# Eight tensor-scalar compares for one tensor-tensor compare, flag tiles with their own loads, and a later wait for source rows in the first product

### What is the reference?

```python
e_feat = concatenate([x[src], x[dst], edge_attr], axis=-1)   # 400000 x 96
h = relu(e_feat @ W1 + b1)                                   # 400000 x 64
v = h @ W2 + b2                                              # 400000 x 32
x_cand = segment_max(v, dst, num_segments=12500)
x = layernorm(x + maximum(x_cand, x))
```

### What does the change do?

The compare in make_hot becomes eight tensor-scalar compares, one for each of the LOW values, against a column of node_id; the tile low_id goes. The keep flags have semaphores of their own and are loaded once the first scan has freed them; the neg flags are issued on odd steps, once the second scan has freed them, and that scan waits for them. In lift, the wait for the transposed source rows moves behind the products with the attribute and destination tiles.

```diff
--- before.py
+++ after.py
@@ -1557,7 +1557,7 @@
     LOW_ORDER = (0, *range(2, LOW), 1)
     LOADED = ROWS - PICKED_LANES
     FIRST_PICKED = RING
-    KEY_STEPS, KEY_PARTS = 10, 6
+    KEY_STEPS, KEY_PARTS = 9, 6
     STEPS = -(-QUARTER // CHUNK)
     TURNS = STEPS // RING
     last_rows = QUARTER - (STEPS - 1) * CHUNK
@@ -1586,7 +1586,6 @@
     src_low = sb("src_low", [P, PICKS], f32)
     src_high = sb("src_high", [P, PICKS], f32)
     low_rows = sb("low_rows", [KEY_COLS, KEY_PARTS * P], f16)
-    low_id = sb("low_id", [P, LOW, 2], f16)
     low_row = sb("low_row", [P, RING, PICKED_LANES * P], f16)
     low_hot = sb("low_hot", [P, 2, LOW, PICKED_LANES * P], bf16)
     chosen = sb("chosen", [P, PICKED_LANES, FEAT, HIGH], f32)
@@ -1603,7 +1602,8 @@
     listed = sem("judge_sources_listed")
     gathered = [sem(f"judge_rows{u}_gathered") for u in range(RING)]
     loaded = [sem(f"judge_edges{u}_loaded") for u in range(RING)]
-    flagged = [sem(f"judge_flags{b}_loaded") for b in range(2)]
+    kept_loaded = [sem(f"judge_keep{b}_loaded") for b in range(2)]
+    neg_loaded = [sem(f"judge_neg{b}_loaded") for b in range(2)]
     src_turned, edges_turned, spaced, held = (sem(f"judge_{what}") for what in (
         "sources_turned", "edges_turned", "firsts_turned", "dst_held"))
     lifted, rectified, sent = (sem(f"judge_{what}") for what in ("hidden_multiplied", "hidden_rectified", "messages_multiplied"))
@@ -1744,23 +1744,28 @@
                 of_pair = bass.AP(of_pair.tensor, of_pair.offset, [[0, P], [1, PICKED_LANES * P]])
                 sp.dma_start(low_row[:, slot], of_pair).then_inc(loaded[u], 16)
 
-            def load_flags(it, b):
+            def load_flags(it, b, tile, of_edges, used, signal):
                 freed = awaited(sp, it * RING + (2 * b + 2 - RING))
                 sp.wait_ge(begun, 1)
-                await_count(sp, held, freed)
-                await_count(sp, topped, freed)
-                first = it * RING * CHUNK + 2 * b * CHUNK
-                for flags, kept in ((keep, D.keep), (neg, D.neg)):
-                    of_each = kept[stretch(first, (GROUPS - 1) * QUARTER + 2 * CHUNK)]
-                    of_each = bass.AP(of_each.tensor, of_each.offset, [[QUARTER, GROUPS], [0, FEAT], [1, 2 * CHUNK]])
-                    sp.dma_start(flags[:, 2 * b:2 * b + 2].rearrange("p s c -> p (s c)"), of_each).then_inc(flagged[b], 16)
+                await_count(sp, used, freed)
+                of_each = of_edges[stretch(it * RING * CHUNK + 2 * b * CHUNK, (GROUPS - 1) * QUARTER + 2 * CHUNK)]
+                of_each = bass.AP(of_each.tensor, of_each.offset, [[QUARTER, GROUPS], [0, FEAT], [1, 2 * CHUNK]])
+                sp.dma_start(tile[:, 2 * b:2 * b + 2].rearrange("p s c -> p (s c)"), of_each).then_inc(signal[b], 16)
+
+            def load_keep(it, b):
+                load_flags(it, b, keep, D.keep, held, kept_loaded)
+
+            def load_neg(it, b):
+                load_flags(it, b, neg, D.neg, topped, neg_loaded)
 
             def one(it, u):
                 load(it, u)
                 if brings_row(it, u):
                     load_row(it, u)
                 if u % 2 == 0:
-                    load_flags(it, u // 2)
+                    load_keep(it, u // 2)
+                if u % 2 and not (isinstance(it, int) and it * RING + u < 3):
+                    load_neg(*((it, 0) if u == 3 else (it - 1, 1)))
 
             sp.wait_ge(S.rows_placed, 16 * NH)
             sp.wait_ge(cuts_gathered, 16 * (GROUPS - 1))
@@ -1768,6 +1773,7 @@
                 sp.dma_start(D.inject[q * QUARTER:q * QUARTER + 1, :], cut_x[0:1, q, :]).then_inc(cuts_placed, 16)
             sp.wait_ge(cuts_placed, 16 * (GROUPS - 1))
             over_steps(sp, one)
+            load_neg(TURNS - 1, 1)
 
         @block.tensor
         def _(pe):
@@ -1776,8 +1782,9 @@
                 await_count(pe, rectified, here - 1)
                 pe.wait_ge(edges_turned, here + 1)
                 pe.wait_ge(held, here + 1)
-                pe.wait_ge(src_turned, here + 1)
                 for part, feat in ((2, attr_feat), (1, dst_feat), (0, src_feat)):
+                    if part == 0:
+                        pe.wait_ge(src_turned, here + 1)
                     for q in range(GROUPS):
                         last = nc.tensor.matmul(p_hid[rows_of_step(u), q], w1[rows_of_quarter(q), part], feat[rows_of_quarter(q), u % 2],
                                                 start=(part == 2), stop=(part == 0))
@@ -1844,7 +1851,7 @@
                 nc.vector.transpose(by_lane(attr_feat[:, u % 2]), attr_rows[:, u]).then_inc(edges_turned, 1)
                 await_count(dve, held, here)
                 nc.vector.transpose(by_lane(firsts[:]), dst_rows[:, u]).then_inc(spaced, 1)
-                dve.wait_ge(flagged[u // 2], it * 32 + 32)
+                dve.wait_ge(kept_loaded[u // 2], it * 16 + 16)
                 dve.wait_ge(spaced, here + 1)
                 nc.vector.tensor_tensor_scan(out=dst_feat[:, u % 2], data0=keep[:, u], data1=firsts[:],
                                              initial=dst_feat[:, 1 - u % 2, CHUNK - 1:],
@@ -1867,14 +1874,14 @@
                 nc.vector.tensor_reduce(src_rows[:, u, LOADED:ROWS, :], chosen[:], AX.X, ALU.add).then_inc(selected, 1)
 
             def make_hot(it, u):
-                many = PICKED_LANES * P // 2
-                nc.vector.tensor_tensor(low_hot[:, u % 2].rearrange("p k (e t) -> p k e t", t=2),
-                                        low_row[:, u].rearrange("p (e t) -> p e t", t=2).unsqueeze(1).to_broadcast([P, LOW, many, 2]),
-                                        low_id[:].unsqueeze(2).to_broadcast([P, LOW, many, 2]), ALU.is_equal).then_inc(hotted, 1)
+                for k in range(LOW):
+                    last = nc.vector.tensor_scalar(low_hot[:, u % 2, k, :], low_row[:, u], S.node_id[:, k:k + 1], None, ALU.is_equal)
+                last.then_inc(hotted, 1)
 
             def top(it, u):
                 here = it * RING + u
                 dve.wait_ge(sent, here + 1)
+                dve.wait_ge(neg_loaded[u // 2], it * 16 + 16)
                 await_count(dve, topped, here)
                 await_count(dve, back, here - 1)
                 nc.vector.tensor_tensor_scan(out=best[:, u % 2], data0=neg[:, u], data1=p_msg[:],
@@ -1906,7 +1913,6 @@
             link(nc.vector.tensor_copy(src_low[:], src_low_i[:].rearrange("p k l -> p (k l)")))
             link(nc.vector.tensor_scalar(src_high_i[:], numbers, 10, None, ALU.logical_shift_right))
             link(nc.vector.tensor_copy(src_high[:], src_high_i[:].rearrange("p k l -> p (k l)")))
-            link(nc.vector.tensor_copy(low_id[:], S.node_id[:, 0:LOW].unsqueeze(2).to_broadcast([P, LOW, 2])))
             x_part = [S.split[:, :, c, :] for c in range(SPLITS)]
             link(nc.vector.tensor_copy(x_part[0], S.x[:]))
             for c in SLICES:
```

### What does the profiler show before the change?

How to read it: one execution, slowest core, us unless ns; L and a number is a source line. 1 busy time by engine, 2 the same in 40 slices (tenths; PEclk the granted TensorE clock), 3 DMA queues, 4 the chain that set the end, 5 groups by cost and what they waited for, 6 DMA issues and landing times. The chain is left out here.

```text
span 11635.2 us, 296734 instructions
## 1 busy us (share of the span) xinstructions
PE 9339.7 (80%) x116348; PEld 7314.3 (63%) x116348; DVE 8396.3 (72%) x10166; ACT 5081.8 (44%) x9306; POOL 7155.9 (62%) x6749
## 2 busy tenths in 40 slices
PE   3666666666666655999996999999999993999999
PEld 3555655565556545999994444444444441999998
DVE  5777777777777766878785666666666665787878
ACT  2555555555555544666662111111111110666666
POOL 6777777777777762313277777777777776131313
PEclk8555555555555557999998999999999996999999
DMA  6333333333333336999994222222222221999998
GB/s 111 101 106 108 108 108 109 107 110 104 110 106 110 110 87 229 367 352 365 347 359 141 78 79 76 76 78 79 76 75 78 78 77 55 364 348 352 348 351 319
DMA packets 952476, 1961.25 MB, mean 169 GB/s; under 512 B 311655, under 2 KB 550205, under 8 KB 951989
## 3 DMA queue, kind: packets, MB, share of 16 engines
q1 hardware_dynamic: 591353, 1680.11, 39.2%
q0 software_dynamic: 217344, 176.00, 8.4%
q10 hardware_dynamic: 143676, 103.81, 2.9%
HBM read 1581.02 MB, written 381.53 MB: 169 GB/s over the span
## 5 line engine op out<-in xcount | busy, mean ns | idle before, releaser
L208 POOL DMA_INDIRECT edge_rows<-table,edge_list x3136 | 2989.8, 953 | 1038.4 <-issue 995.5
L1700 POOL DMA_INDIRECT judge_edges_src_rows<-table,judge_ring x2560 | 2690.1, 1051 | 780.1 <-issue 778.9
L759 PE MATMUL attend_and_count_counts<-attend_and_count_hot_hi,attend_and_count_hot_lo 128*128 128x98 bf16 x15680 | 1568.5, 279 | 1103.4 <-DVE attend_and_count_hot_lo L786 773.0
L1542 POOL DMA_INDIRECT x_sb<-slot_sums,last_slot x588 | 929.3, 1580 | 2413.1 <-DMA slot_sums<-propagate_norm_whole 1244.7
L1809 PE MATMUL judge_edges_p_pick<-split,judge_edges_low_hot 128*128 128x384 bf16 (+1 forms) x13824 | 2327.1, 330 | 7.3 <-DVE judge_edges_src_rows L1867 4.4
L759 PEld LDWEIGHTS attend_and_count_counts<-attend_and_count_hot_hi,attend_and_count_hot_lo 128*128 128x128 bf16 x15680 | 1204.9, 132 | 1469.1 <-issue 743.6
L1809 PEld LDWEIGHTS judge_edges_p_pick<-split,judge_edges_low_hot 128*128 128x128 bf16 x13824 | 1337.2, 98 | 1095.4 <-issue 124.6
L886 ACT CAST attend_and_count_stage<-attend_and_count_counts 128x392 uint8<-128x392 f32 x3920 | 1567.5, 517 | 158.7 <-PE attend_and_count_counts L759 158.4
L786 DVE TENSOR_TENSOR attend_and_count_hot_hi<-attend_and_count_p_ramp,attend_and_count_key_hi 128x3136 bf16<-128x3136 bf16 x490 | 872.3, 1780 | 855.3 <-ACT attend_and_count_key_lo L855 855.0
L1278 PE MATMUL propagate_norm_p_dense<-split,propagate_norm_part 128*128 128x96 bf16 x24304 | 1098.1, 207 | 214.4 <-ACT propagate_norm_part L1170 190.8
L1278 PE MATMUL propagate_mean_p_dense<-split,propagate_mean_part 128*128 128x96 bf16 x24304 | 1090.5, 207 | 213.2 <-ACT propagate_mean_part L1170 192.6
(11 more groups left out here) (300 smaller groups left out, 14002.8 us busy)
## 6 DMA issues: line engine op xcount, KB each, us to landing
propagate_mean_raw<-matrix SPq DMA_DIRECT2D x372, 1568.0 KB
propagate_norm_raw<-matrix SPq DMA_DIRECT2D x372, 1568.0 KB
matrix<-attend_and_count_stage SPq DMA_DIRECT2D x245, 784.0 KB
scan<-attend_and_count_out SPq DMA_DIRECT2D x196, 272.0 KB
edge_rows<-table,edge_list POOLq DMA_INDIRECT x3136
inject<-attend_and_count_zeros SPq DMA_DIRECT2D x49, 1024.0 KB
judge_edges_dst_rows<-inject SPq DMA_DIRECT2D x195, 256.0 KB
judge_edges_attr_rows<-in_edge_attr_dram SPq DMA_DIRECT2D x195, 256.0 KB
```

Source lines behind the costliest of these rows:

```text
L208: nc.gpsimd.indirect_dma_start(out=S.edge_rows[:, u, g, j, :], out_offset=None, in_=D.table0[:, :], in_offset=rows_of(S.edge_list[:, u, g, ...
L759: last = nc.tensor.matmul(counts[:, bank, NH * k:NH * k + NH], hot_lo[:, u, slot, :], hot_hi[:, u, slot, :], start=True, stop=True)
L1542: nc.gpsimd.indirect_dma_start(out=S.x[:, h, :], out_offset=None, in_=D.slot_sums[0:j * BLOCK, :], in_offset=rows_of(S.last_slot[:, h:h + ...
L1700: nc.gpsimd.indirect_dma_start(out=src_rows[:, u, lane, :], out_offset=None, in_=D.table2[:, :], in_offset=rows_of(ring[:, u, lane:lane + ...
```

### How fast was the old version?

| what | value |
|---|---|
| time, median of 3 runs | 11665.94 us (11652.18 to 11671.17) |
| profiled execution, its own time | 11637.21 us |
| its span | 11635.2 us |
| PE busy | 9339.7 us (80%) |
| VectorE (DVE) busy | 8396.3 us (72%) |
| ScalarE (ACT) busy | 5081.8 us (44%) |
| GpSimd (POOL) busy | 7155.9 us (62%) |

### Did it help?

Run time went down by 1.5%.

The changed kernel takes 11486.97 us (median of 4 runs, 11476.05 to 11511.2) against 11662.92 us before: ratio 0.9853, 95% interval 0.9834 to 0.9871, or 176 us less. The prediction was 11,545 us with a range of 11,470 to 11,620.

The account below looks back on a forecast made before the run. GpSimd's gathers were taken to bound the edge stage; the shorter compares were to save 120 us (between 60 and 150), the flags and later wait zero, giving 11,545 us, range 11,470 to 11,620.

Parts of the forecast that it names:

- GpSimd sets the pace: Edge stage, 196 steps of 17.6 us: GpSimd's gathers, busy 2,016 us plus 584 us of issue in 2,600, wait for nobody.
- The compare holds gathers up: One-hot compare of 1.71 us on VectorE: a gather starting under it takes 1.80 us instead of 0.94; about 0.9 us a step.
- The size of that term: Edge stage: gain from replacing the long compare by eight short ones, forecast at 120 us, nearer the slip-in case.
- waits out all eight: Case in which a gather must wait for all eight new compares: about 0.3 us a step gained, 60 us over 192 steps.
- slips in between: Case in which a gather gets in between two of the new compares: about 0.8 us a step gained, 150 us.
- The flags and the later wait counted as zero: Flags loaded apart, ending a 7 us wait in every other step, and PE's earlier start: off GpSimd's path, zero gain.
- The way to the other side: New compares at 0.5 us each hold gathers for all 4 us, over 2 us a step more: about 12,060 us; slower 0.04.

### Why was the prediction right, and where two of its steps missed?

**GpSimd sets the pace: right.** The prediction read this from gathers whose busy time and issue time together filled the stretch. After the change they fill it again (1988.9 + 612.5 us in the 2,600 us from 6800 to 9400), and the stage's gathers lost 153 us, all of it in their own busy time (2690.1 to 2536.9 us), with the gather count unchanged.

**The compare holds gathers up: right, and the main cause.** The prediction put about 0.9 us a step on it. Before, gathers that started under the 1.72 us tensor-tensor compare lost 1.04 us a step; in the changed kernel, under eight tensor-scalar compares, they lose 0.07. Those 0.97 us times 192 steps are 186 us; the scan takes 0.16 us a step more than before (0.52 instead of 0.36), 31 us back, which leaves the 153 us by which the gathers got shorter. With the old compare put back and all the rest of the change kept, the kernel took 11673.6 us, the time of before (ratio 1.0003); with the new compares alone it took 11539.0 us. So the compares are the main cause of the 176 us: without them the rest of the change gains nothing, and alone they give three quarters of it. The Trainium skill, "SBUF — State Buffer", section "Who interferes with whom", states that an instruction of VectorE with two inputs in SBUF contends with a GpSimd instruction that reads SBUF, that one in a two-port mode contends with GpSimd in general, and that who comes first blocks the other; the rows of this case agree for the long tensor-tensor compare (a gather of 2.49 us under it instead of 0.94) and for the scan with both inputs in SBUF (1.5).

**The size of that term: 120 us were forecast, the gain was 176.** The prediction took a value between "waits out all eight" (60 us) and "slips in between" (150 us). The gather slips in between, nearly free of cost: 111 of the 112 late gathers from 6800 to 9400 us waited only for the one short compare under which they started, about 0.1 us each. The term, put at 0.6 us a step, measured 0.97. (The 16.8 us a step that the prediction expected of GpSimd go with 150 us; with 120 us it is 17.0. Measured were 16.83.) The length was mis-sized too: eight compares were put at 1.4 us, of which 0.07 for the start of each, and take 2.0; the start of a further one is some 0.14 us. That did no harm, as VectorE has slack and a gather gets in at the boundaries between short instructions. Length and kind of the compare were tried apart. One tensor-scalar compare of 3072 elements takes VectorE only 1.0 us, and the kernel takes 11536.5 us, 50 more than with eight that take 2.0. Eight tensor-tensor compares of 384 elements take 2.2 us, and the kernel takes 11586.1: there 59 of 202 late gathers missed the first boundary and waited for further compares, up to all eight. So both count, that the instructions are short and that they are tensor-scalar. Why a boundary between two tensor-tensor compares is missed so often stays open. Per element a tensor-scalar is the faster (3072 in 0.98 us against 1.72), so by an estimate from those two its data takes at most 0.12 of the 0.24 us from one short compare to the next, and that of a tensor-tensor 0.21 of 0.26; the time lost by gathers, 0.07 and 0.48 us a step, goes the same way, but the rows show no idle time between the short compares, and what frees the gather there was not measured. The Trainium skill, "VectorE: DVE Perf Modes", section "The perf-mode tier table (the rule you actually need)", has tensor-scalar on bf16 data in SBUF in a mode of twice the rate of tensor-tensor's (693 against 1224 ns for 2048 elements); 0.98 against 1.72 us here, on f16 data, is the same proportion.

**The flags and the later wait counted as zero: missed.** The prediction put both parts at nothing, since neither is on GpSimd's path. Without the new compares they are worth nothing, as forecast. But the compares alone gave 131 us, not 176. With them GpSimd needs 16.7 us a step, and VectorE and TensorE, held up by flags that come 7 us late in every other step, needed 17.1 (34.2 us for a held and an unheld step). They fell behind until the four buffers of source rows were full, GpSimd then had to wait (37.8 us in all), and the next stage started 59.5 us after the last gather instead of 18.3. The prediction compared GpSimd's step with the 15.8 us of a step of TensorE that is not held up; it did not ask what the mean of a held and an unheld step would be under the faster GpSimd, which is what these two parts are worth. The new compares with the flags loaded apart took 11493.2 us, the new compares with the later wait 11497.0, so about 45 of the 176 us (176 less 131) need one of them, and the second adds no more than a few microseconds. Only the early flags take the limit away: with them GpSimd waits for nobody. With the later wait in their place the flags still set the pace, at 16.87 us a step where GpSimd needs 16.6, and the next stage starts 56.2 us after the last gather; that this comes to the same time is luck.

**The way to the other side** (compares of 0.5 us each that hold gathers throughout) did not come: they follow each other at 0.24 us and cost the gathers 0.07 us a step.

### What carries over to other kernels?

Where GpSimd issues the gathers that set the pace, look at the length of each gather against the shortest ones, and at what VectorE was doing when the long ones started; cutting a long VectorE instruction into short ones can be worth more than making it faster, even if VectorE then works longer. It depends on the kind of the short ones too, so both have to be measured. A wait that costs nothing under the present limit has to be weighed against the limit after the change, as the mean over all steps, the held ones too. And when the parts of a change are tried apart, one that is worth nothing alone can still carry a quarter of the gain together with another, and two variants of the same time can have different limits: which engine waits for which tells them apart.

### What did the runs show of the hardware?

- A gather that starts while VectorE runs a tensor-tensor compare with both inputs in SBUF ends 0.82 us after the compare has ended, instead of 0.94 us after its own start (147 of 147 in the kernel before, up to 2.5 us long); behind the scan with both inputs in SBUF it is 0.75 us. A single tensor-scalar of 3072 16-bit elements holds it too (1.47 us).
- In a run of eight tensor-scalar compares of 384 elements a late gather waits for one of them (111 of 112); in a run of eight tensor-tensor compares of that size 59 of 202 late gathers waited for more than one, and the longest took 2.73 us.
- The second scan, one of whose inputs lies in PSUM, holds nothing: of some 150 gathers that started under it in each kernel, none was late. In the kernel with one tensor-scalar compare it and the gather under it are:

```profile
8008.88 1.27 DVE L1886 TENSOR_TENSOR_SCAN judge_edges_best<-judge_edges_neg,judge_edges_best,judge_edges_p_msg 128x512 f32<-128x512 bf16 x1
8009.06 0.95 POOL L1700 DMA_INDIRECT judge_edges_src_rows<-table,judge_ring  x1 [0.30 <-issue]
```

- Cutting one tensor-scalar of 3072 elements in eight costs VectorE about 1.0 us (0.98 to 2.0), some 0.14 us for each further instruction. Cutting one tensor-tensor of that size costs about 0.5 us (1.72 to 2.2).
- The gathers' start times lock to the VectorE instruction that held one of them, so that a second one can hit a gather in each step. With the old compare and early flags the scan starts 1.85 us after the end of the compare and a gather 0.52 to 0.55 us after the scan, in 148 of 148 steps: 0.57 us a step lost under it, where it was 0.36 while every other scan came late. In the changed kernel, with 0.52 us a step, that distance is spread from 0.1 to 1.1 us; why the scan costs as much there was not tried apart.
